# A perceiver layer with routed experts: head attention's first groups reordered, and tokens dispatched through an inverse table, a gather and a scatter for each block

### Which function is being tuned?

```python
x = x + xattn(layernorm(x), ctx)      # 3 rounds: softmax over slots against ctx (8 x 1601 x 512), then a GRU cell
x = x + attn(layernorm(x))            # 16 heads of 32; (B,S,3D).reshape(B,H,S,3*hd) mixes rows and heads
xf = layernorm(x).reshape(512, 512)
logits = xf @ router_w + router_b     # 8 experts
topk_vals, topk_idx = top_k(logits, 2)
gates = softmax of the two values
routed[e] = silu(xf @ w1[e]) * (xf @ w3[e]) @ w2[e]     # 512 -> 256 -> 512
x = x + sum_e gates[:, e] * routed[e] + sum_s shared[s]  # 2 shared experts of the same form
```

### What does the change do?

In head attention the copy of the queries of group 1 is made in the projection stage, the scores of group 1 are computed behind the first turned probabilities, one of two runs of warming products is halved, and the splits of expert weights inside the group loop begin one group sooner on ScalarE and on VectorE.

In the experts the zero fill and the scatter of input rows are gone. The rows are stored once, in token order (`x16_scratch`); their low halves are made on GpSimd. VectorE builds comparison matrices from each token's place, TensorE multiplies them into an inverse table (for each place its token, and the row of `y_scratch` that its result goes to). For each block GpSimd gathers 128 rows into SBUF, SyncE transposes from there, and GpSimd scatters the block's result. At the end SyncE loads the results with four plain transfers.

```diff
 (project_qkv: the buffer of zeros, its memset and its DMA are taken out)
-            sp.dma_start(e.xg_d.rearrange("(p b) d -> p b d", b=each), nothing[HD:P].unsqueeze(1).to_broadcast([P - HD, each, 2 * D])).then_inc(e.zeroed, 16)
...
-                if j == NJ - 2:
+                if j >= NJ - 2:
                     act.wait_ge(moved, 8 * HG * 16)
-                    q_block(act, h, folded[0], 0)
+                    q_block(act, h, folded[0], j - NJ + 2)
...
 (head_attention, ScalarE)
             v_block(0)
-            q_block(act, h, qT, 1)
-            v_block(1)
             for k in range(B):
-                if k + 2 < B:
+                if 0 < k and k + 2 < B:
                     q_block(act, h, qT, k + 2)
                 v_in(k)
+                if k == 0:
+                    v_block(1)
                 if k >= 1:
                     vals_high(k - 1)
                 probs_turned(k)
+                if k == 0:
+                    q_block(act, h, qT, 2)
...
-                if 2 <= k < B - 1:
-                    wall_high(act, e_all, IN_PROJECT + TWICE * (k - 2), IN_PROJECT + TWICE * (k - 1))
+                if 1 <= k < B - 1:
+                    wall_high(act, e_all, IN_PROJECT + TWICE * (k - 1), IN_PROJECT + TWICE * k)
...
 (head_attention, VectorE)
-                if k >= 3:
-                    wall_low(dve, e_all, IN_PROJECT + TWICE * (k - 3), IN_PROJECT + TWICE * (k - 2))
+                if k >= 2:
+                    wall_low(dve, e_all, IN_PROJECT + TWICE * (k - 2), IN_PROJECT + TWICE * (k - 1))
...
 (head_attention, TensorE)
-            head_scores(pe, h, kT, 1)
-            keep_busy(pe, c, value[:, 1], 2 * WARM)
+            keep_busy(pe, c, value[:, 1], WARM)
             for k in range(B):
...
                 turn_probs(k)
+                if k == 0:
+                    head_scores(pe, h, kT, 1)
...
 (experts, SyncE)
-            sp.wait_ge(scattered, 2 * RT * 16)
+            for t in range(RT):
+                sp.wait_ge(x16_lo, t + 1)
+                sp.dma_start(x16_d[t * P:(t + 1) * P, :], x16[:, t].rearrange("p i d -> p (i d)")).then_inc(x16_stored, 16)
             for k in range(NB):
                 if k >= 4:
                     sp.wait_ge(hid_done, FIRST + k - 3)
-                sp.dma_start_transpose(xg[:, k % 4], e.xg_d[k * P:(k + 1) * P, :]).then_inc(xg_in[k % 4], 16)
+                sp.wait_ge(rows_in[k % 4], 16 * (k // 4 + 1))
+                sp.dma_start_transpose(xg[:, k % 4], rows_of[:, k % 4]).then_inc(xg_in[k % 4], 16)
+            for s in range(RT):
+                sp.wait_ge(y_stored[s], 16 * len(range(s, NB, RT)))
+            for t in range(RT):
+                sp.dma_start(got[:, :, t], y_d[1:1 + 2 * ROWS, :].rearrange("(j t p) d -> t p j d", j=2, t=RT)[t]).then_inc(got_in[t], 16)
...
 (experts, GpSimd: the scatter of rows and the gathers of results are taken out; four small tables are made)
+            for t in range(RT):
+                pool.wait_ge(x16_hi, t + 1)
+                pool.tensor_tensor(x16[:, t, 1].rearrange("p (c r) -> p c r", c=DC), e.xn[:, t],
+                                   x16[:, t, 0].rearrange("p (c r) -> p c r", c=DC), ALU.subtract).then_inc(x16_lo, 1)
+            def gather(k):
+                if k == 0:
+                    pool.wait_ge(x16_stored, 16 * RT)
+                    pool.wait_ge(token_out, 1)
+                if k >= 4:
+                    pool.wait_ge(xg_in[k % 4], 16 * (k // 4))
+                pool.indirect_dma_start(rows_of[:, k % 4], None, x16_d[:, :],
+                                        bass.IndirectOffsetOnAxis(token_of[:, k:k + 1], axis=0)).then_inc(rows_in[k % 4], 16)
+            for k in range(4):
+                gather(k)
+            pool.wait_ge(goes_out, 1)
+            for k in range(NB):
+                pool.wait_ge(y_copied, k + 1)
+                pool.indirect_dma_start(y_d[:, :], bass.IndirectOffsetOnAxis(goes_to[:, k:k + 1], axis=0),
+                                        ysb[:, k % RT], None).then_inc(y_stored[k % RT], 16)
+                if k + 4 < NB:
+                    gather(k + 4)
...
 (experts, ScalarE)
                 act.activation(ysb[:, k % RT], yb[:, k % RT], ACT.Copy, scale=1.0 / (WS * GS)).then_inc(y_copied, 1)
-                act.wait_ge(y_copied, k + 1)
-                act.dma_start(y_d[k * P:(k + 1) * P, :], ysb[:, k % RT]).then_inc(y_stored[k % RT], 16)
...
 (experts, VectorE: in find_places; rows_low is taken out)
-                dve.tensor_copy(where_i[:], where[:]).then_inc(placed, 1)
+                dve.wait_ge(tables, 4)
+                (three steps: block and place within the block of each token)
+                for j in range(2):
+                    dve.tensor_tensor(low_is[:, j], within[:, j].unsqueeze(2).to_broadcast([P, RT, P]),
+                                      row_no.unsqueeze(1).to_broadcast([P, RT, P]), ALU.is_equal).then_inc(placed, 1)
+                st.after(st(dve.tensor_tensor(block_is, behind[:, :, :, 0:NB], behind[:, :, :, 1:NB + 1], ALU.subtract)))
+                for i in range(2):
+                    dve.tensor_tensor(id_at[:, i], block_is, ids[:, i].unsqueeze(3).to_broadcast([P, 2, RT, NB]), ALU.mult).then_inc(placed, 1)
...
+            def tokens_out():
+                dve.wait_ge(tabled, 1)
+                dve.tensor_copy(token_of[:], table[:, 0:NB]).then_inc(token_out, 1)
...
 (experts, TensorE, ahead of turn(1))
+                if b == 2:
+                    pe.wait_ge(placed, 4)
+                    for jt in range(2 * RT):
+                        mm = pe.matmul(table.rearrange("p (i k) -> p i k", i=2), low_is[:, jt // RT, jt % RT], id_at[:, :, jt // RT, jt % RT],
+                                       start=(jt == 0), stop=(jt == 2 * RT - 1), skip_group_check=True)
+                    mm.then_inc(tabled, 1)
```

More of the change, by code:

```diff
@@ L1344, in project_qkv @@
         wT, xT = big.wT, big.xT
-        room = e.room[:].bitcast(F16)
-        nothing = room[:, 2 * DC * D:2 * DC * D + 2 * D]
         wo_raw = e.room[:, (DC + 1) * D:(2 * DC + 1) * D].rearrange("p (c d) -> p c d", c=DC)
@@ L1350, in project_qkv @@
         small = sb("p_small", [P, 3, RT])
-        cleared = sem("cleared")
         wo_in, b_turned, b_out, projected, proj_out, moved, dve_done = (sem(n) for n in (
@@ L1385, in _ @@
                     fold(sp, j, s, i, ii, moved if s < 2 else big.v_moved)
-            sp.wait_ge(cleared, 1)
-            each = NB * P // (P - HD)
-            sp.dma_start(e.xg_d.rearrange("(p b) d -> p b d", b=each), nothing[HD:P].unsqueeze(1).to_broadcast([P - HD, each, 2 * D])).then_inc(e.zeroed, 16)
         @block.gpsimd
         def _(pool):
-            pool.memset(nothing, 0.0).then_inc(cleared, 1)
             for j in range(2 * HG, NJ):
@@ L1634, in _ @@
                     v_block(k + 2)
-                if 2 <= k < B - 1:
-                    wall_high(act, e_all, IN_PROJECT + TWICE * (k - 2), IN_PROJECT + TWICE * (k - 1))
+                if 1 <= k < B - 1:
+                    wall_high(act, e_all, IN_PROJECT + TWICE * (k - 1), IN_PROJECT + TWICE * k)
             vals_high(B - 1)
-            wall_high(act, e_all, IN_PROJECT + TWICE * (B - 3), IN_PROJECT + TWICE * (B - 3) + 2)
+            wall_high(act, e_all, IN_PROJECT + TWICE * (B - 2), IN_PROJECT + TWICE * (B - 2) + 2)
             for t in range(BEFORE):
                 tile_high(act, e_all, turn_bank(t), t)
-            wall_high(act, e_all, IN_PROJECT + TWICE * (B - 3) + 2, IN_HEADS)
+            wall_high(act, e_all, IN_PROJECT + TWICE * (B - 2) + 2, IN_HEADS)
         @block.vector
@@ L1698, in _ @@
                     vals_low(k - 1)
-                if k >= 3:
-                    wall_low(dve, e_all, IN_PROJECT + TWICE * (k - 3), IN_PROJECT + TWICE * (k - 2))
+                if k >= 2:
+                    wall_low(dve, e_all, IN_PROJECT + TWICE * (k - 2), IN_PROJECT + TWICE * (k - 1))
             vals_low(B - 1)
             add_y(RT - 2)
-            wall_low(dve, e_all, IN_PROJECT + TWICE * (B - 3), IN_PROJECT + TWICE * (B - 3) + 2)
+            wall_low(dve, e_all, IN_PROJECT + TWICE * (B - 2), IN_PROJECT + TWICE * (B - 2) + 2)
             for t in range(BEFORE):
                 tile_low(dve, e_all, turn_bank(t), t)
-            wall_low(dve, e_all, IN_PROJECT + TWICE * (B - 3) + 2, IN_HEADS - 4)
+            wall_low(dve, e_all, IN_PROJECT + TWICE * (B - 2) + 2, IN_HEADS - 4)
             add_y(RT - 1)
@@ L1881, in experts @@
         in_0, in_1, in_2 = e.free
+        rows_of = in_0[:, 0:4 * D].bitcast(F16).rearrange("p (b d) -> p b d", b=4)
         x16 = in_0[:, 2 * RT * D:3 * RT * D].bitcast(F16).rearrange("p (t i d) -> p t i d", t=RT, i=2)
@@ L1893, in experts @@
         LAST = RT - 1
+        table = route[:, 4 * RT * NE:4 * RT * NE + 2 * NB]
         rank = sb("e_rank", [P, NE])
@@ L1901, in experts @@
         where = sb("e_where", [P, 2, RT])
-        where_i = sb("e_where_i", [P, 2, RT], I32)
```

(61 more changed lines are left out.)

### Where does the old version spend its time?

The page is one execution under the profiler, slowest core; times in us unless marked ns, Lnnn a source line. Parts: engine busy times, 40 slices in busy tenths (PEclk is TensorE's granted clock), DMA queues, the critical chain, the costliest instruction groups (busy, mean ns, idle before and its releaser), DMA issues. The chain is left out here.

```text
span 890.2 us, 38960 instructions
## 1 busy us (share of the span) xinstructions
PE 757.9 (85%) x17814; PEld 635.9 (71%) x17814; DVE 586.7 (66%) x1129; ACT 365.2 (41%) x736; POOL 162.0 (18%) x430
## 2 busy tenths in 40 slices
PE   5697879998988998988998989978979797689991
PEld 2544879998988998988998989977854674334440
DVE  3977557876775785876785776547466697873223
ACT  3776425333535333535333431112157685342330
POOL 3020210311320411220411230202001022130003
PEclk9799799999999999999999999989979899799996
DMA  8979970375391455292366191420464924243514
GB/s 336 386 153 175 264 123 4 61 88 175 39 204 80 58 85 182 29 192 103 57 88 179 24 171 59 95 54 2 144 225 116 309 88 144 71 142 97 135 66 154
DMA packets 177951, 114.77 MB, mean 129 GB/s; under 512 B 146364, under 2 KB 156660, under 8 KB 174588
## 3 DMA queue, kind: packets, MB, share of 16 engines
q1 hardware_dynamic: 167148, 99.94, 46.8%
q10 hardware_dynamic: 8640, 6.56, 2.5%
q0 software_dynamic: 2000, 5.80, 2.1%
HBM read 61.94 MB, written 12.85 MB: 84 GB/s over the span
## 5 line engine op out<-in xcount | busy, mean ns | idle before, releaser
L1065 PE MATMUL banks<-qa,ctxT 128*128 128x64 f16 x3744 | 119.5, 195 | 20.4 <-issue 11.4
L1065 PEld LDWEIGHTS banks<-qa,ctxT 128*128 128x128 f16 x3744 | 115.9, 99 | 22.7 <-issue 12.5
L1016 PEld LDWEIGHTS banks<-wall,whhT 128*128 128x128 f16 x3456 | 107.4, 98 | 11.4 <-issue 5.7
L1016 PE MATMUL banks<-wall,whhT 128*128 128x64 f16 x3456 | 110.2, 193 | 5.1 <-issue 5.1
L1016 PE MATMUL banks<-qa,wall 128*128 128x64 f16 x3456 | 106.7, 194 | 3.9 <-issue 3.8
L1016 PEld LDWEIGHTS banks<-qa,wall 128*128 128x128 f16 x3456 | 104.1, 99 | 4.7 <-issue 4.1
L1084 PEld LDWEIGHTS banks<-qa,wall 128*128 128x128 f16 (+1 forms) x1872 | 88.2, 100 | 9.8 <-issue 9.7
L1084 PE MATMUL banks<-qa,wall 128*128 128x64 f16 (+1 forms) x1872 | 89.3, 196 | 5.4 <-issue 2.8
L1084 PE MATMUL banks<-wall 128*128 128x64 f16 (+1 forms) x936 | 88.1, 196 | 5.2 <-issue 5.2
L1084 PEld LDWEIGHTS banks<-wall 128*128 128x128 f16 (+1 forms) x936 | 84.5, 100 | 1.9 <-issue 1.9
L571 ACT ACTIVATE wall<-wall 128x832 f32<-128x832 f32 x24 | 21.5, 897 | 121.2 <-DVE wall L769 121.2
(11 more groups left out here) (291 smaller groups left out, 1477.6 us busy)
## 6 DMA issues: line engine op xcount, KB each, us to landing
wall<-in_ctx_dram SPq DMA_DIRECT2D x17, 1024.0 KB, 10.5
wall<-in_L_ffn_routed_w_dram SPq DMA_DIRECT2D x23, 512.0 KB, 7.5
unit<-in_ctx_dram SPq DMA_DIRECT2D x6, 1024.0 KB, 8.5
xg_scratch<-room SPq DMA_DIRECT2D x1, 3840.0 KB, 17.9
y_scratch<-room ACTq DMA_DIRECT2D x15, 256.0 KB, 2.0
ctxT<-in_L_xattn_gru_wih_dram SPq DMA_DIRECT2D x3, 1024.0 KB, 17.5
ctxT<-in_L_xattn_gru_whh_dram SPq DMA_DIRECT2D x1, 3072.0 KB, 26.5
ctxT<-in_L_attn_Wqkv_dram SPq DMA_DIRECT2D x12, 256.0 KB, 8.3
```

The source lines that it names most:

```text
L1016: mm = pe.matmul(dst[o], a, b, start=start, stop=True, skip_group_check=True)
L1065: mm = pe.matmul(score[n][:, t * K:(t + 1) * K], a, q, start=(k == 0), stop=(k == 3 * DC - 1), skip_group_check=True)
```

### How fast was the old version?

| | |
|---|---|
| median of 3 | 892.59 us (890.53 to 900.38) |
| the profiled execution: its own time | 892.14 us |
| its span | 890.2 us |
| mean granted TensorE clock | 0.952 |
| busy: PE / DVE / ACT / POOL | 757.9 / 586.7 / 365.2 / 162.0 us |
| head attention (span time) | 691.2 to 760.2 us |
| experts | 760.5 to 890.2 us |
| first routed block on TensorE | 796.83 us |

### What was expected?

The prediction took the kernel as a mixture of waits until the routed blocks, where TensorE sets the pace: 892.6 + 38 (loop) - 5 (head attention) + 1.5 (shared blocks) - 5.5 (end) = 921.6; predicted 920 us, range 903 to 934.

### Did it help?

Change in run time: +5.7%.

The changed kernel takes 944.84 us (median of 4, 943.41 to 946.17) against 891.56 us (888.28 to 900.38) for the kernel before in the same series: a ratio of 1.0573, 95% interval 1.0539 to 1.0608. It is 53 us slower, and 11 us beyond the upper end of the predicted range. The profiled execution has a span of 942.2 us (890.2 before) and a mean granted clock of 0.924 (0.952).

A forecast was written before the change was run, and what follows sets the result against it.

The forecast's parts named there:

- The loop and its six waits: Routed blocks: gather of block k+4 behind block k's copy and scatter; blocks 4 to 14 wait, six times 6.4, +38 us.
- The size of one turn: Routed blocks: copy to transposed rows 8.8 us on top of a 5.96 us round, a pair 14.8 instead of 8.4.
- indirect transfer 2.9: Routed blocks: time for the indirect transfer on the path from copy to next product, 2.9 us of 8.8.
- transpose 3.3: Routed blocks: time for the transpose on the path from copy to next product, 3.3 us of 8.8.
- round 5.96: Routed blocks: TensorE's round for one block with slow products, 5.96 us; about 4.2 at full speed.
- scatter's pick-up and descriptors: Routed blocks: scatter's share of the path ahead of the gather, estimated at about 2 us of 8.8.
- the slow products: Routed blocks: products behind an idle gap of some 3 us run at 4.35 us instead of 2.59.
- The forecast's own way to a small loss: Routed blocks: gather and transpose land in 5 us, clock stays up, pair 9.8, loop costs 8, kernel 891; within 1%: 0.06.
- Head attention, forecast -5: Head attention: TensorE no longer waits 5.8 us for group 1's queries; with a few splits earlier, 5 us off.
- The shared blocks, forecast +1.5: Shared blocks: vector work for the inverse table delays them, +1.5 us.
- The end, forecast -5.5: Kernel's end: eight gathers become four plain loads of the same 2 MB, about 8 us, behind a slower scatter: -5.5 us.
- The zero fill: Dispatch: removing the 3.8 MB fill leaves no path, so no term in the sum.

### Why the direction was right and the size too small

**The main cause.** The changed kernel asks for the rows of block k+4 only after the result of block k has been copied and its scatter issued, one round of TensorE's pipeline before it needs them, and the way from copy to transposed rows is 10 us long. TensorE waits six times, 37.2 us in all, and starts each pair of blocks at half clock, which makes its products 13.3 us longer. With the same gathers issued eight blocks ahead, and nothing else changed, the kernel took 890.99 us instead of 944.84, and the stretch from the first routed product to block 14's fell from 109.7 to 60.3 us (59.2 in the kernel before).

**The loop and its six waits.** The prediction had the loop (each gather behind the copy and the scatter of the block four earlier, with one round of slack), the blocks that wait (4, 6, ..., 14) and the half clock behind each wait. All three came so. With the gather moved in front of the scatter, the path got 1.3 us shorter and the stretch 7.8 us, six times that; the kernel took 934.54 us.

**The size of one turn: the step that failed.** The forecast summed the way from the end of a round to the next product to 8.8 us and a pair of blocks to 14.8 (8.4 without the loop), six times 6.4 or +38 us. Measured on the chain are some 10.1 us and a pair of 16.6 (8.2 in the kernel before), and the stretch grew by 50.5. Term by term (forecast, then the mean of the chain's turns): indirect transfer 2.9, 3.7; transpose 3.3, 4.0; round 5.96, 6.5; scatter's pick-up and descriptors 2, 1.6; copy 0.61 both times; and 0.3 for hand-overs that had no term. The 2.9 was the wrong row: it was what a scatter out of SBUF took. A gather of result rows into SBUF was there to be read in the kernel before as well, from 560 to 892 us, and the new gathers took 4.0 (median):

```profile
room<-y_scratch,e_where_i POOLq DMA_INDIRECT x8, 3.8
```

And the slow products were priced by a single case of 4.35 us; behind idle times of 5.4 to 7.2 us they take 4.35 to 5.30. With products whose result nobody reads kept running through most of the wait they took 2.76 or less from the second wait on, a pair 15.0 and the kernel 932.92 us. The forecast's own way to a small loss, gather and transpose landing 5 us behind the copy at full clock, did not come: the two transfers alone took 7.7 on average.

Six turns at 1.8 us more than forecast, and the pair before at 8.2 instead of 8.4, are 12 of the 23 us that the forecast of 921.6 fell short. The rest is in the smaller terms below: 4.2 in head attention, 4.8 in the shared blocks and 3.1 at the end, less 1.6 us by which head attention happened to start sooner in the profile.

The Trainium skill says, on the page "TensorE: Matmul & The Clock Gate", under "Loop structure matters more than you think", that a loop with a long wait for DMA ahead of its products runs them cold; by that rule the trace agrees, with 4.35 to 5.30 us against 2.59.

**Head attention, forecast -5.** The forecast took the wait of 5.8 us for the second group's queries as 5 us of gain. The wait is gone, and yet the stage went from 69.2 to 68.4 us only. With this part of the change alone the kernel took 894.42 us (ratio 1.0018, not distinguishable), and the stage 70.3. In the trace the granted clock is 0.82 to 0.83 instead of 0.90. In the kernel before the products behind the wait are back at 2.4 GHz by 699 us, after 16 warming products; in the changed kernel, which has 8 there, they run at 1.2 GHz from 692.4 to about 707 us (eight warming products take 1.89 us instead of 1.05). Doubling both runs of warming products brought the clock back to 0.89 and the stage only 0.6 us. So by these profiles the clock is the smaller part of the missing gain. What the forecast had wrong is that a wait at the head of a chain of eight groups is gain for the whole stage: the third group is normalised no earlier for it: its normalising products begin on VectorE 19.3 us into the stage in the kernel before and 19.7 in the changed one. What holds the third group back was not tried and stays open.

**The shared blocks, forecast +1.5.** They grew by 6.3 us. They end with the last split of the weights on VectorE, which lets the first routed product go. With the old head attention and the new dispatch they took the same 42.7 us, so the new dispatch is enough to bring this about. In the trace VectorE is busy 3.0 us more (34.0 against 31.0) and idle 3.3 more. On the busy side are the table (VectorE 2.9 us between 774.7 and 777.8) and instructions that wait inside for GpSimd, which now makes the low halves of the rows; 2.6 us of VectorE's own work on these halves is gone against it. VectorE's timeline of the changed kernel shows it (start, length, line, form); the same line just before took 0.16 us:

```profile
759.89 0.16 DVE L85 SCALAR_TENSOR_TENSOR e_root<-e_root 128x2 f32<-128x2 f32 x1
...
760.49 1.09 DVE L85 SCALAR_TENSOR_TENSOR e_root<-e_root 128x2 f32<-128x2 f32 x1
761.62 1.80 DVE L2169 TENSOR_SCALAR unit<-unit,e_mv,e_root 128x512 f32<-128x512 f32 x2
```

GpSimd ran two subtractions for the low halves, 2.26 us in all, from 760.42 on. The two scalings took 1.00 us before. The Trainium skill, on the page "SBUF — State Buffer", under "Who interferes with whom", says that a VectorE instruction with two SBUF inputs contends with a GpSimd instruction that reads SBUF; by that rule the trace agrees, with 1.09 us against 0.16. The idle part is a chain: TensorE waits 3.0 us for VectorE until 781.0, falls to half clock (six products 2.77 us, the next twelve 3.79), and VectorE waits for it in turn. Up to that wait's end the changed kernel has lost 3.6 us, and in the slow products another 2.5.

The second part is not the dispatch's alone. With only the head attention part changed and the old dispatch, TensorE waited 3.45 us at the same place, the same eighteen products took 2.77 and 4.09 us, and the shared blocks 40.2 us. In the kernel before the wait was 1.77 us and the products ran at full clock. The forecast had a term for VectorE's work and none for this fall of the clock. The two parts were read off the traces, and no run tried either by itself.

**The end, forecast -5.5.** Four plain loads instead of eight gathers: with the loop repaired the last stretch is 29.2 us against 34.2, so 5.0 us are real. From the landing of the last scatter to that of the last load, forecast at about 8 us, it took 6.1 us in the changed kernel and 7.7 with the gathers eight ahead. In the changed kernel 2.4 of the 5.0 us show, as block 14's products, at half clock behind the sixth wait, give the rest back. The zero fill, which the forecast put at nothing, left no trace in the time of the old head attention: 69.2 us with it and 69.35 without.

**What the change is worth without its loop.** With the gathers eight blocks ahead the ratio to the kernel before is 0.9973 (0.9942 to 1.0004), which is no difference that can be told from none. In the profiles 5 us are won at the end and about 1 in head attention, and 6.3 lost in the shared blocks and 1.1 in the routed ones, +1.6 in all.

### What carries over to other kernels?

When a prefetch is put on an engine's queue behind an instruction that waits for a result, its lead is no longer the number of buffers but what is left after that wait: count rounds between the releasing event and the need, and compare with the whole latency of the path, here one round of 4.1 us against 10. Issue a prefetch on what frees its buffer, not on what happens to stand before it in program order: here the buffers were free, and a lead of eight blocks instead of four was worth 54 us. Price a transfer by a row of the same kind and direction, and price every wait of TensorE together with the products behind it.

### What did the runs show of the hardware?

- An indirect gather of 128 rows of 2 KB from DRAM into SBUF landed 4.0 us behind its issue (median), and took 3.3 to 4.3 us on the chains; an indirect scatter of as many bytes the other way took 2.7 (3.6 in the run with the gather ahead of the scatter). GpSimd was busy for 1.0 us with each, with 0.3 between two.
- A transposing DMA of 128 x 1024 float16 landed in 3.3 us (median) with DRAM as its source, in 3.4 with SBUF, and in 4.4 with SBUF and more transfers in flight (127 GB/s against 82); single ones took 3.0 to 5.5.
- Twelve products of `up` took 2.59 us at full clock, and 4.35 to 5.30 behind idle times of 5.4 to 7.2 us. With 44 products of 256 columns issued into that time, of which up to 2.3 us stayed idle, all but the first case took 2.76 or less (the first 4.45).
- In one profile each, a filling transfer of 3.8 MB in front of the weights' loads cost head attention nothing that shows (69.2 us with it, 69.35 without) in the old order, where the splits begin a group later; in the new order the stage took 70.3 us with it and 68.4 without.
